# Attention on eight cores: each head's causal mask product directly behind that head's score product

## The diff under test

In a diagonal step the mask product of a head is issued directly behind the head's score product, and `s_done` is raised by it. The separate loop over the four heads at the end of the scores is gone. The products, their operands and their number stay as they are.

```diff
                 mm = pe.matmul(ps[:, off:end], ks[g % 2][0:MROWS, k // CT, h, k % CT * P:(k % CT + 1) * P],
                                qs[g % 3][0:MROWS, h, off:end], start=True, stop=not diagonal(n))
-                if not diagonal(n):
-                    mm.then_inc(s_done, 1)
-
-            def hide(n):
-
-                off = offset(n)
-                for h in range(HG):
-                    pe.matmul(ps_s[h][:, off:off + OWN_ROWS], ident_h[:, :], causal[:, :], start=False, stop=True)\
-                      .then_inc(s_done, 1)
+                if diagonal(n):
+                    mm = pe.matmul(ps[:, off:off + OWN_ROWS], ident_h[:, :], causal[:, :], start=False, stop=True)
+                mm.then_inc(s_done, 1)
...
                     scores(n, h)
                     if h % 2 and h // 2 < len(todo):
                         unit(todo[h // 2])
-                if diagonal(n):
-                    hide(n)
                 rest = todo[HG // 2:]
```

## The computation

```python
h = layernorm(x, gamma1, beta1)                      # x: 2 x 2048 x 512, 16 heads of 32
Q = (h @ Wq + bq).reshape(B, T, 16, 32).transpose(0, 2, 1, 3)   # K, V likewise
scores = jnp.einsum('bhqd,bhkd->bhqk', Q, K) / np.sqrt(32)
scores = jnp.where(causal, scores, -jnp.inf)
attn = jax.nn.softmax(scores, axis=-1)
ctx = jnp.einsum('bhqk,bhkd->bhqd', attn, V)
x1 = x + ctx.transpose(0, 2, 1, 3).reshape(B, T, C) @ Wo + bo
h2 = layernorm(x1, gamma2, beta2)
x2 = x1 + gelu(h2 @ W1 + b1) @ W2 + b2
return x + gate * (x2 - x)
```

## The kernel as it stood

| What | Value |
|---|---|
| time, median of 3 runs | 554.69 us (553.38 to 556.91) |
| the profiled execution: its own time, span of its slowest core | 556.82 us, 555.0 us |
| spans of the eight cores | 544.0 to 555.0 us |
| busy: TensorE products, weight loads | 456.5 us (82%), 324.5 us (58%) |
| busy: VectorE, ScalarE, GpSimd | 310.6 us (56%), 186.5 us (34%), 161.5 us (29%) |
| score products (L1252), 288 | 67.7 us |
| mask products (L1261), 256 | first at 239.7 us, last at 421.5 us |
| maxima's score products (L104), 120; VectorE's two reductions of them | 53.7 us; 47.8 and 32.4 us |
| exponentials (L1135), 288 | 83.8 us |

### One profiled run, no edit

One profiled execution on the slowest core, in us unless ns is written; L12 is line 12 of the kernel. 1 busy time (PEld: TensorE's weight loads), 2 busy tenths in 40 slices (PEclk: granted clock), 3 DMA queues, 4 the chain that ended last, 5 costly groups with the idle time before them and its releaser, 6 DMA issues. The chain is left out here.

```text
span 555.0 us, 7623 instructions; the slowest of 8 cores (544.0 to 555.0 us)
## 1 busy us (share of the span) xinstructions
PE 456.5 (82%) x2913; PEld 324.5 (58%) x2913; DVE 310.6 (56%) x589; ACT 186.5 (34%) x445; POOL 161.5 (29%) x123
## 2 busy tenths in 40 slices
PE   0461694996998959748999999999997839999996
PEld 0340583885886747533456446457675628888885
DVE  3969299377294239806767764655511575643243
ACT  2131611511514202022335444745652362324210
POOL 0645674714705500000000200200211574626410
PEclk9965788887889969958999999999998858888999
DMA  8941036064038582079223825600000552322002
GB/s 203 319 177 61 0 113 209 2 149 174 1 126 158 119 241 100 16 159 187 57 48 74 186 58 117 134 1 2 1 4 15 179 150 76 86 67 78 0 1 76
DMA packets 33593, 54.46 MB, mean 98 GB/s; under 512 B 3090, under 2 KB 10386, under 8 KB 33298
## 3 DMA queue, kind: packets, MB, share of 16 engines
q1 hardware_dynamic: 33556, 53.97, 37.0%
HBM read 41.25 MB, written 12.58 MB: 97 GB/s over the span
## 5 line engine op out<-in xcount | busy, mean ns | idle before, releaser
L1135 ACT ACTIVATE probs<-ps_s 128x256 f32<-128x256 f32 (+15 forms) x288 | 83.8, 379 | 117.2 <-PE ps_s L1261 113.7
L1252 PE MATMUL ps_s<-q_stack,k_stack 98*128 98x256 f32 (+15 forms) x288 | 67.7, 328 | 5.1 <-PEq L157 3.3
L1110 POOL TENSOR_TENSOR cx<-o_sb,rec_b 128x512 f32<-128x512 f32 (+1 forms) x5 | 5.3, 1056 | 224.5 <-DVE rec_b L1201 224.5
L1252 PEld LDWEIGHTS ps_s<-q_stack,k_stack 98*128 98x128 f32 x288 | 48.7, 194 | 32.1 <-ACT probs L1135 23.3
L1164 DVE TENSOR_REDUCE mpart<-ps_m 128x1 f32<-128x512 f32 x72 | 47.8, 688 | 27.8 <-PE ps_m L104 27.8
L104 PE MATMUL ps_m<-k_stack,q_stack 96*128 96x512 f32 x120 | 53.7, 456 | 7.9 <-DMA k_stack<-k_scratch 4.1
L1440 POOL TENSOR_TENSOR w_lo<-w_stage,w_hi 128x512 fp32r<-128x512 f32 x32 | 46.8, 1491 | 39.3 <-ACT w_hi L1455 39.3
L1167 DVE CUSTOM_DVE_ANT_0 junk_b<-ps_m,mask_keys 128x512 bf16<-128x512 f32 x48 | 32.4, 690 | 39.0 <-PE ps_m L104 38.3
L1275 PE MATMUL ps_o<-probs,v_all 128*32 128x256 f32 (+15 forms) x576 | 45.1, 386 | 0.4 <-issue 0.2
L1280 PE MATMUL ps_sum<-probs,ones 128*32 128x256 f32 (+15 forms) x576 | 43.5, 375 | 0.0
L104 PEld LDWEIGHTS ps_m<-k_stack,q_stack 96*128 96x128 f32 x120 | 22.5, 191 | 33.3 <-DVE mpart L1164 13.4
(11 more groups left out here) (194 smaller groups left out, 949.7 us busy)
## 6 DMA issues: line engine op xcount, KB each, us to landing
k_stack<-k_scratch SPq DMA_DIRECT2D x48, 256.0 KB, 6.3
k_scratch<-qk_out SPq DMA_DIRECT2D x16, 512.0 KB, 6.3
w_stage<-in_w SPq DMA_DIRECT2D x32, 256.0 KB, 3.3
xtf<-in_xt SPq DMA_DIRECT2D x4, 1024.0 KB, 7.4
xn<-in_x SPq DMA_DIRECT2D x4, 1024.0 KB, 11.1
q_stack<-q_scratch SPq DMA_DIRECT2D x12, 256.0 KB, 8.3
q_scratch<-qk_out SPq DMA_DIRECT2D x4, 512.0 KB, 2.7
v_all<-in_expert_t SPq DMA_DIRECT2D x1, 1024.0 KB, 10.9
```

Source lines behind the costliest of these rows:

```text
L1135: nc.scalar.activation(probs[n % PROBS][:, h, off:end], ps_s[(HG * n + h) % SCORE_BANKS][:, off:end], ACT.Exp, scale=SCALE).then_inc(exp_d ...
L1252: mm = pe.matmul(ps[:, off:end], ks[g % 2][0:MROWS, k // CT, h, k % CT * P:(k % CT + 1) * P], qs[g % 3][0:MROWS, h, off:end], start=True, ...
```

## Forecast, written ahead of the run

The prediction took TensorE's order of work to bound the attention: 15 us of uncovered loads less 1.5 to 3 us for earlier exponentials gave +12 us. Weighed to +9.5 us on 554.7 us, it forecast 564 us, range 554 to 574.

## Timing with the edit

The edit cost 2.4% of the run time.

The kernel became slower: 567.77 us (567.3 to 569.09) against 554.13 us, a ratio of 1.0241 with a 95% interval of 1.020 to 1.0281, or 13.6 us. The profiled execution took 567.67 us and its slowest core spans 565.9 us (555.0 before).

What follows compares the result with a forecast made beforehand.

Steps and rivals of the forecast that it cites:

- TensorE hardly feels the late exponentials: Attention: TensorE stood idle for ScalarE's exponentials only 1.5 us, so earlier scores return about 1.5 us, perhaps 3.
- neighbours don't overlap across a change of kind: Attention, TensorE: a mask's load starts only when the product ahead is through; 0.11 to 0.15 us exposed per big load.
- about four big loads in a step lose their cover: Diagonal steps: loads of second and fourth score and both units stand exposed, 0.11 to 0.15 us each.
- only some 3 us remain: Attention, the alternative: the mask's load overlaps the score ahead of it, leaving some 3 us of loss; no separate chance given.
- +0.4 us in wide steps: Attention, wide steps: exposed loads less the saving at the step's end lengthen each by 0.4 us.
- the 0.35 us that the sum gave to 28 wide steps: Attention: the sum over 64 steps counts 28 steps at 0.35 us of growth each.
- +0.2 us in narrow steps: Attention, narrow steps: each grows by 0.2 us; the sum counts 16 of them.
- +0.12 us where TensorE waits for VectorE: Attention, steps waiting for VectorE: first half of the loss is swallowed, about 0.12 us left; the sum counts 20.
- the lost cover, put at 15 us: Attention: exposed loads less the saved mask block, summed over 64 steps, cost 15 us before the gain from earlier exponentials.
- The forecast of +12 us: Attention: 15 us of loss less 1.5 to 3 us for earlier exponentials gives +12 us.
- +9.5 us: Whole kernel: +12 us weighed with the case where some 3 us remain, taken as +9.5 us on 554.7 us.
- the MLP follows the attention: Behind the attention: the MLP comes after it, so the attention's +9.5 us reaches the kernel's end.

## Afterwards

### Why the prediction had the direction and much of the size, but half a reason

The main cause: a mask product streams only 32 columns and can't cover the load of the score or unit (512-column score product for the maxima) behind it, which takes about 0.11 us. As a block at the end of the scores, four masks cost 0.20 us together. Between the scores, each of them lets the next big load stand open. At the full clock the scores, units and masks of a step with 256 query columns grew from 1.27 to 1.65 us, 45 steps compared at that clock from 100.98 to 108.59 us, and the attention by 9.2 us on the median core (184.8 to 194.0 us). With the masks in pairs, two behind every second score, half of the growth of a wide step remained (2.48 us before the change, 2.67 in pairs, 2.86 after the change). With the mask product widened to 192 columns a wide step grew by nothing more (2.86 us), so the load does run under a product that lasts long enough.

The Trainium skill's page "TensorE: Matmul & The Clock Gate" gives, in its section "LDWEIGHTS (loading the stationary operand)", a load time that goes by the columns alone, 128/1.2 = 107 ns here. The traces agree for fp32r (loads 0.11 to 0.12 us apart), not for bfloat16 (two loads of the identity within 0.05 us).

- That TensorE hardly feels the late exponentials held. The 1.5 us that TensorE had waited for ScalarE's exponentials vanished, and ScalarE held back to the last mask cost about 1 us in the masked steps that could be compared.
- That neighbours don't overlap across a change of kind (fp32r to bfloat16 and back), so that about four big loads in a step lose their cover, is the step that failed in its reason. The count of open loads fits, the reason does not. The mask's own load does wait for the fp32r product ahead of it, but with the mask in fp32r it no longer waited, and the steps stayed long (3.53 us with 288 columns, against 3.59 us with bfloat16 masks in the same order and 3.19 us before). And on the way back there is no such rule: an fp32r load did run under a bfloat16 mask of 192 columns. So the alternative that the prediction built on it, that only some 3 us remain if the mask's load does overlap the score ahead of it, was no alternative: that overlap, tried with an fp32r load, is worth 0.06 us of a wide step.
- The growth of a step, +0.4 us in wide steps, held where no other wait took part of it: 0.39 to 0.40 us with 288 and 256 columns. Over all steps of 224 columns and more in the second and third head groups it was 0.27 us on average, against the 0.35 us that the sum gave to 28 wide steps. +0.2 us in narrow steps was too much: 0.24 us with 192 columns, about 0.15 us with 160 to 96, 0.06 us with 64. +0.12 us where TensorE waits for VectorE held in the first group (0.02 to 0.12 us in its steps with 384 to 256 columns) and not in the second, where steps with units grew by up to 0.40 us: VectorE was less often the limit than I took it to be.
- So the lost cover, put at 15 us, was too large: with the 1 us that early exponentials gave back, the 9.2 us of the attention mean some 10 us. The forecast of +12 us was then weighed down to +9.5 us for an alternative that was none. That +9.5 us came so near to the 9.2 us is luck.
- That the MLP follows the attention, so the loss reaches the end, held: behind the attention the cores took 128.0 to 130.6 us (128.7 to 132.9 us before). But the whole grew by 13.6 us, not by 9.2 us. In the two profiled executions the slowest core, core 5 in both, differs by 10.9 us, the median of the eight spans by 7.8 us. On core 5 the first head group took 69.4 us (60.2 us before), because the clock stayed at its 1.2 GHz level for 37.5 us around its start (17.1 us before); the stages ahead of the attention and behind it took less. Such a stretch was in no term of the sum. Whether the new order causes it was not settled, and for the runs without a trace the split of the 13.6 us is not shown.

### What to carry to other kernels

Here a product cost more than its columns: it also had to cover the weight load behind it. A short product belongs beside others as short, or where the next load is small, and not one by one between big ones; grouping four of them costs four small loads, spreading them uncovers a big load each. And an engine that waits a long time (here 113.7 us of ScalarE) is no gain to be had, as long as the engine that sets the time does not wait for it.

### What the runs showed of the hardware that I had not expected

Overlap of a load with the product ahead depends on the direction. A bfloat16 load of the identity started 0.23 us after the load of the fp32r score ahead of it with 256 columns and 0.20 us after it with 192, so it followed the length of the score's product; in fp32r it started after 0.11 us; and an fp32r load ran under a bfloat16 product, since 160 columns more in each mask cost a wide step nothing. The Trainium skill's page "TensorE: Matmul & The Clock Gate" tells in its section "Weight-path perf modes — Fast Weight Load (FWL) and DoubleRow" that loads of 128 weights of a type other than FP32 are read faster. The identity's bfloat16 loads agree: a pair of them takes 0.05 us, while fp32r loads came 0.11 us apart.

The clock. Windows of the changed kernel over the same part of the attention (columns: us; PE, PEld, DVE, ACT and POOL busy; granted clock; DMA). Core 0, then core 5:

```profile
255.00:265.00 10.00, 9.29 (x58) 3.76 (x57) 6.61 (x15) 3.40 (x8) 0.00 (x0) 1.00 0.51 106
```

```profile
255.00:265.00 10.00, 9.48 (x32) 3.35 (x30) 4.08 (x9) 2.08 (x4) 0.00 (x0) 0.50 0.29 61
```

Both had started the attention within 0.8 us of each other; core 0 had risen to 1.00 (2.4 GHz level), core 5 stood at 0.50 (1.2 GHz level) and got 32 products done instead of 58. In the kernel before no core stayed at 0.50 for more than 20.5 us at this place, in the changed one two of eight did (23.9 and 37.5 us). With the widened masks, on another chip, all eight stayed for 13.7 us and then rose to 0.81 only. The last eight steps, which have only scores, masks and weighing, show another case. Core 5 with the fp32r mask, then core 0 with the wide mask:

```profile
436.00:459.00 23.00, 23.00 (x194) 18.26 (x196) 1.39 (x4) 9.70 (x33) 1.85 (x3) 0.50 0.01 1
```

```profile
424.00:434.00 10.00, 10.00 (x163) 7.55 (x166) 1.39 (x4) 5.70 (x29) 1.87 (x3) 1.00 0.01 2
```

By its records TensorE was busy without a gap in both, yet the clock was 0.50 in the first and 1.00 in the second. Such a fall makes these eight steps 23.8 us long instead of 13.2 us (core 7 of the same run), more than anything that the order of the products changes. It is not bound to the new order: in the kernel before three of eight cores lost 1.5 us to a short fall in these steps (13.8 instead of 12.3 us). What decides whether it comes was not tried.
